# Two loads of the attention stage, issued at the end of the step in front

**Trace summary.** One profiled execution on the slowest core, in us unless ns is written; L12 is line 12 of the kernel. 1 busy time (PEld: TensorE's weight loads), 2 busy tenths in 40 slices (PEclk: granted clock), 3 DMA queues, 4 the chain that ended last, 5 costly groups with the idle time before them and its releaser, 6 DMA issues. The chain is left out here.

```text
span 1375.1 us, 26479 instructions
## 1 busy us (share of the span) xinstructions
PE 977.1 (71%) x7549; PEld 894.4 (65%) x7549; DVE 876.3 (64%) x2083; ACT 589.5 (43%) x1248; POOL 767.1 (56%) x1060
## 2 busy tenths in 40 slices
PE   3257888779778788886840018789999999756763
PEld 3246777768677677675740017789989899756653
DVE  7044566566665666565641216998778778649998
ACT  0234545455445455543510115666666666521220
POOL 3322235566566565666577005888888888822333
PEclk9778899988988988988955558999999999967785
DMA  3333345455554554445232685455655555357774
GB/s 105 79 102 108 110 126 149 154 157 149 160 152 150 152 163 154 146 151 163 91 105 95 261 291 170 143 158 171 188 178 178 171 175 180 91 197 271 256 271 151
DMA packets 134422, 220.81 MB, mean 161 GB/s; under 512 B 17859, under 2 KB 107181, under 8 KB 130224
## 3 DMA queue, kind: packets, MB, share of 16 engines
q1 hardware_dynamic: 108560, 164.23, 39.4%
q0 software_dynamic: 21408, 51.18, 10.0%
q10 hardware_dynamic: 4352, 4.20, 0.9%
HBM read 130.07 MB, written 97.57 MB: 166 GB/s over the span
## 5 line engine op out<-in xcount | busy, mean ns | idle before, releaser
L1393 PE MATMUL ps_gu<-x_hi,gu_s 128*96 128x256 f32 x1272 | 290.1, 313 | 57.0 <-DVE act L1374 48.7
L1160 POOL DMA_INDIRECT yk_scratch<-y_sb,ids x254 | 272.6, 1073 | 71.5 <-issue 54.6
L649 DVE TENSOR_REDUCE mx<-ps 128x2 f32<-128x512 f32 x256 | 174.8, 689 | 173.3 <-PE ps L852 171.1
L341 POOL DMA_INDIRECT xs_scratch<-rows,slot_u x192 | 192.6, 1003 | 105.8 <-issue 97.1
L1393 PEld LDWEIGHTS ps_gu<-x_hi,gu_s 128*96 128x96 f32 x1272 | 206.9, 182 | 59.6 <-issue 44.9
L501 ACT ACTIVATE pt<-ps 128x512 f32<-128x512 f32 x256 | 152.9, 601 | 138.5 <-PE ps L865 133.4
L1393 PE MATMUL ps_gu<-x_lo,gu_s 128*96 128x256 f32 x636 | 192.6, 303 | 0.0
L852 PE MATMUL ps<-k_st,q_st 128*128 128x256 f32 x512 | 131.7, 343 | 49.1 <-issue 42.7
L863 PE MATMUL ps<-q_st,k_st 128*128 128x256 f32 x512 | 153.3, 318 | 1.3 <-ACT pt L501 1.0
L865 PE MATMUL ps<-nmx,sel 128*128 128x256 f32 x512 | 144.1, 301 | 0.0
L1407 PE MATMUL ps_x<-ident,xin 128*128 128x128 f32 x508 | 81.9, 285 | 81.4 <-DMA xin<-xs_scratch 67.1
(11 more groups left out here) (198 smaller groups left out, 2219.5 us busy)
## 6 DMA issues: line engine op xcount, KB each, us to landing
xin<-xs_scratch SPq DMA_DIRECT2D x127, 264.0 KB
wres<-yk_scratch SPq DMA_DIRECT2D x16, 1536.0 KB, 6.8
q_st<-qk_scratch SPq DMA_DIRECT2D x64, 256.0 KB
k_st<-qk_scratch SPq DMA_DIRECT2D x64, 256.0 KB
xs_scratch<-padt SPq DMA_DIRECT2D x33, 264.0 KB, 2.6
qk_scratch<-qk_hi SPq DMA_DIRECT2D x64, 128.0 KB
qk_scratch<-qk_lo SPq DMA_DIRECT2D x64, 128.0 KB
wres<-in_wall SPq DMA_DIRECT2D x1, 5120.0 KB, 28.3
```

The costliest lines, as they stand in the source:

```text
L341: g.indirect_dma_start(out=xs_dram, out_offset=bass.IndirectOffsetOnAxis(ap=slot_u[:, n.p, j, k:k + 1], axis=0), in_=rows[:, n.p, j, k], i ...
L649: v.tensor_reduce(mx[:, :, h], ps1[h % 2][:], axis=AX.X, op=ALU.max).then_inc(s["max_done"], 1)
L1160: g.indirect_dma_start(out=yk_dram, out_offset=bass.IndirectOffsetOnAxis(ap=ids[:, c % IB, i:i + 1], axis=0), in_=y_sb[:, c % YB, i], in_o ...
L1393: ins = t.matmul(out, a, b, start=start and i == 0, stop=stop and i == len(terms) - 1)
```

**Old kernel.**

- time, median of 3 runs (lowest to highest): 1377.71 us (1377.71 to 1381.5)
- the profiled execution's own time: 1376.81 us
- span of the profiled execution: 1375.1 us
- busy: TensorE, VectorE, ScalarE, GpSimd: 977.1, 876.3, 589.5, 767.1 us
- DMA queue q1 (direct transfers): 164.23 MB, 39.4% of 16 engines' span
- DMA queue q0 (GpSimd's indirect transfers): 51.18 MB, 10.0%

**Reference program.**

```python
mod = (_silu(L0_c) @ L0_wmod).reshape(L0_c.shape[0], 6, 1, -1)
sa, ca, ga, sb, cb, gb = (mod[:, 0], mod[:, 1], mod[:, 2], mod[:, 3], mod[:, 4], mod[:, 5])
...
h = _layernorm(x, axis=-1) * (1 + ca) + sa
x = x + ga * _L0_attn_ref(h, ...)
h = _layernorm(x, axis=-1) * (1 + cb) + sb
x = x + gb * _L0_ffn_ref(h, ...)
```

**Patch.** The two loads that the step issued for `n4` near its beginning are issued near the end of the step in front, where the same batch is `n3`: behind the second half of the stacked loads and ahead of the wait for h2. What they wait for (the sum and the normed rows of the batch before them) stays the same.

```diff
@@ -247,14 +247,6 @@
                     sp.dma_start(xs[:, n0.p], tokens(x, n0)).then_inc(x_loaded[n0.p], 16)
-                if n4:
-                    ge(sp, s["x1_ready"], n4.n)
-                    sp.dma_start(x4[:], tokens(x, n4)).then_inc(s["x4_loaded"], 16)
-
-                    ge(sp, s["h2t_ready"], n4.n)
-                    ge(sp, s["modr_stored"], 16)
-                    sp.dma_start(modbc[:], modr_dram[bass.ds(n4.n, 1), 0:2 * D].rearrange("a (j c) -> (a j) c", j=2)
-                                 .partition_broadcast(P)).then_inc(s["bc_loaded"], 16)
                 if n1:
@@ -286,6 +278,13 @@
                         sp.dma_start(tokens(x1_dram, n4), x1[:]).then_inc(s["x1_stored"], 16)
+                if n3:
+                    ge(sp, s["x1_ready"], n3.n)
+                    sp.dma_start(x4[:], tokens(x, n3)).then_inc(s["x4_loaded"], 16)
+                    ge(sp, s["h2t_ready"], n3.n)
+                    ge(sp, s["modr_stored"], 16)
+                    sp.dma_start(modbc[:], modr_dram[bass.ds(n3.n, 1), 0:2 * D].rearrange("a (j c) -> (a j) c", j=2)
+                                 .partition_broadcast(P)).then_inc(s["bc_loaded"], 16)
                 if n4:
                     sp.wait_ge(s["h2_ready"], n4.done())
```

**After the run.** The kernel needs nearly the same time, 0.33% more.

The kernel with the change took 1384.72 us (median of 20 runs, 1381.7 to 1388.83), the kernel before 1381.06 us (median of 20 runs, 1374.15 to 1385.52): a ratio of 1.0033, 95% interval 1.0021 to 1.0044. It is slower, by little and clearly. The profiled execution of after took 1385.31 us, close to its median; that of before (1376.81 us) lies 4 us under its own, so the two spans, 1383.6 and 1375.1 us, show more than the difference that is to be explained.

A forecast was written before the change was run, and what follows sets the result against it. It took VectorE's 28.0 us wait for x in ten attention steps, behind one backed-up in-order queue, as the bound; about 28 us saved and 28 us spent gave no change that matters, 1377 us, range 1350 to 1402.

The forecast's parts named there:

- the sum: Ten looped attention steps: about 28 us saved on x's wait, about 28 us spent on xs's, net close to zero.
- x's wait would move to xs: VectorE, ten looped steps: the 28.0 us wait at line 768 moves to line 603, xs taking x's place as last to land.
- modbc's part of the queue takes the place of x's: SyncE's queue: x's part no longer follows xs, modbc's now precedes it, both 256 KB, so the wait's size stays.
- removing the wait would be worth anything up to 28 us: VectorE at line 768: removing its ten waits for x alone would be worth at most 28 us.
- the queue was still backed up when SyncE wakes: SyncE's queue, served in order, stays backed up through some 10 us without an issue; x and modbc only pass h2 and xs.
- count each transfer by its 256 KB: SyncE's queue: x's and modbc's parts were taken as equal, both 256 KB, so one replaces the other ahead of VectorE's load.
- The strongest way to slower: SyncE's queue: modbc occupies it for 5.74 us ahead of xs; ten steps lose up to 57 us, about 1430 us.
- SyncE's own time is not lost: SyncE, end of the step in front: the waits put before x and modbc end before h2 is ready.

**Why the prediction was right or wrong.**

The main cause of the measured outcome, shown: the loop of the attention is paced by the stacked loads of k, whose source is broadcast over an outermost dimension of 2 and which run on two of the sixteen DMA engines (a share of 0.13 while they alone move). SyncE's queue had no packet in flight for only 2.1% of the loop. All that SyncE sends behind them, x, xs, modbc and the store of h2, waits for these two engines, wherever in the step it is issued. With the k loads split into two of 16 partitions each, the kernel before took 1272.51 us instead of 1378.92 (ratio 0.9233, 0.9219 to 0.9248) and the load of xs landed in 3.5 us instead of 18.6; the changed kernel with the same split took 1273.11 us. Split into as many loads of the same size along the heads, with the broadcast of 2 kept, the kernel took 1381.36 against 1377.72 us. So moving x and modbc could change only the order behind the two engines, and not their pace.

The step that failed was the sum: "about 28 us saved and about 28 us spent, close to zero". It took VectorE's wait for x at line 768 as what the step hung on, and put TensorE's wait for the stacked k loads at nothing. That wait grew from 8.3 to 16.9 us in ten steps, while VectorE's two waits together stayed the same.

- That x's wait would move to xs was half right. In ten steps VectorE waited 15.5 us for x and 12.9 us for xs, 28.4 us in all, after 28.0 us for x alone. The total is as forecast, but more than half of it stayed with x, which took 27.6 us to land instead of 18.6.
- That modbc's part of the queue takes the place of x's, so that nothing is added, was wrong. The last load that VectorE needs has three transfers between it and the k loads (x, modbc, the store of h2), where it had two (the store of h2, xs). With modbc alone moved, the wait for x grew from 28.0 to 32.3 us.
- That removing the wait would be worth anything up to 28 us was not borne out. With x alone moved, VectorE's two waits fell to 9.4 us, and the kernel was not faster (1.0014, 1.0001 to 1.0028), for TensorE waited 31.6 us at the k loads where it had waited 8.3.
- The loss stands in that same wait of TensorE. From before to after, the three waits together (VectorE's for x and for xs, TensorE's at the k loads) grew from 36.3 to 45.3 us in ten steps, 9.0 us; the step grew from 39.62 to 40.37 us, 7.5 us in ten. With x alone moved it was 4.7 us of waits and 5.0 us of steps, with modbc alone 3.4 and 2.9 us. So in the profiled executions the loss of the loop can be read wait by wait. In the medians of 20 runs it is smaller, 3.7 us.
- That the queue was still backed up when SyncE wakes was right, and the sign was there: a store sent after 10 us without an issue took 18.2 us to land. To count each transfer by its 256 KB was wrong: what is backed up is two engines. As the runs are read here, a load of x over all sixteen engines is done when its slowest share is done, and two shares stand behind the k loads.
- The strongest way to slower, modbc occupying the queue for its 5.74 us in each of ten steps, had the sign and not the size (1377.71 us and 57 us are 1435 us, too, and not 1430). That issue is long because of what is queued ahead of it: with the k loads split it takes 0.35 us. With modbc alone moved the kernel lost 0.20% (0.08 to 0.31), 2.6 us and not 57.
- That SyncE's own time is not lost was slightly off. In one step of the trace after, the issue of modbc ran from 446.49 to 453.88, and the store of h2 left right behind it at 454.09, 17.8 us ahead of VectorE's sum at 471.88; before, it left 19.0 us ahead (445.62 to 464.61). No run tells whether this costs anything.

What stays open is why the same loads, in another order, make the step 0.75 us longer at all. The loss is gone once the k loads are split (ratios of 0.9233 without the change and 0.9229 with it, intervals of 0.003), so it belongs to the two backed-up engines. Two numbers go with it. SyncE's queue had no packet in flight for 0.8 us of a step before and 1.2 us after, about half of the 0.75 us. And the packets of that queue, the same 108,560, took 39.4% of the 1375.1 us span before and 40.0% of 1383.6 us after, 541.8 and 553.4 us for a mean engine. Packets that take longer, because they meet other traffic, would fit that; no run isolates either.

The predicted 1377 us also rested on a time before of 1377.71 us from three runs; the 20 runs beside the result gave 1381.06 us.

**What to carry to other kernels.**

When a load that is issued earlier lands no earlier, look at what it stands behind, and at how many DMA engines that uses. Here the sign was a stretch with a DMA share of 0.13, two sixteenths, while transfers took 18 us to land. Widen such loads before any order of issue is tuned: here an outermost dimension of 16 instead of 2 was worth 106 us, and the new order cost 3.7 us. And price a wait by what would end last without it: behind the 28 us at one line stood a wait on the same engines that showed as 8 us, and as 32 us once VectorE's waits were down to 9.

**What the runs showed of the hardware that was not expected.**

Transfers that use few engines delay later wide ones on the same queue: the 256 KB loads of x for the first norm landed in 18.6 us behind the k loads and in 3.5 us when these were split, with the same bytes in all. The page "DMA: Bandwidth & Descriptors" of the Trainium skill states, under "Why a DMA increments its semaphore by 16 and not by 1", that the number of engines is the largest up to 16 that divides the slowest dimension above size 1 of both sides, which gives 2 for these loads and 16 for the split ones; the control that kept the 2 and won nothing agrees. The time of an issue on SyncE is no property of the transfer: modbc took 5.74 us to issue with the two engines backed up and 0.35 us without, at the same place and with the same shape (medians of its 16 issues 4.77 and 0.36 us).
